# Values of the first lot in the output banks, two more groups rounded on GpSimd, and an identity turned ahead of TensorE's first work

**Profiler page.** The page is one execution under the profiler, slowest core; times in us unless marked ns, Lnnn a source line. Parts: engine busy times, 40 slices in busy tenths (PEclk is TensorE's granted clock), DMA queues, the critical chain, the costliest instruction groups (busy, mean ns, idle before and its releaser), DMA issues.

```text
span 329.4 us, 14541 instructions
## 1 busy us (share of the span) xinstructions
PE 306.5 (93%) x5853; PEld 286.0 (87%) x5853; DVE 237.9 (72%) x828; ACT 198.2 (60%) x459; POOL 124.3 (38%) x181
## 2 busy tenths in 40 slices
PE   3999999999999999999999999999999889999940
PEld 3789899989999999999999999988899579999940
DVE  3866568778777877878788787799767388777740
ACT  4856755665566565755666556664569766667510
POOL 2717121323223132331323313235554246745543
PEclk9999999999999999999999999999999999999995
DMA  6999500100010010001001000001101101100000
GB/s 205 313 314 375 216 13 4 34 3 20 5 34 20 2 38 2 20 18 20 21 2 36 18 5 21 2 18 29 26 27 26 27 8 35 41 28 16 28 18 16
DMA packets 11697, 17.32 MB, mean 53 GB/s; under 512 B 1488, under 2 KB 7792, under 8 KB 11120
## 3 DMA queue, kind: packets, MB, share of 16 engines
q1 hardware_dynamic: 10096, 13.22, 12.8%
q0 software_dynamic: 1536, 3.17, 3.2%
HBM read 10.05 MB, written 6.33 MB: 50 GB/s over the span
## 4 chain that ended last, share of the span: by engine, by line
PE 89%; issue 3%; DVE 2%; POOL 2%; ACT 2%; DMA 1%; POOLq 0%; ACTq 0%; SPq 0%; DVEq 0%
PE ps_p L1260 30%; PE ps_p L1492 10%; PE ps_m L1409 9%; PE ps_o L1512 9%; PE ps_o L1326 6%; PE ps_o L1339 5%; PE ps_s L1303 4%; PE ps_t L1403 4%; PE ps_t L1315 4%; PE ps_m L1355 2%; PE ps_t L1355 2%; POOL out_dram L552 1%; PE ps_s L1254 1%; DMA w_full<-in_L_attn_w_qkv_dram 1%; DVE expo L1190 1%
## 5 line engine op out<-in xcount | busy, mean ns | idle before, releaser
L451 POOL TENSOR_TENSOR og<-num,rden 128x512 f32<-128x512 f32 x32 | 33.6, 1049 | 126.7 <-DVE num L796 126.7
L582 ACT ACTIVATE expo<-ps_p 128x512 f32<-128x512 f32 x64 | 38.4, 600 | 51.4 <-PE ps_p L1260 51.4
L769 DVE SCALAR_TENSOR_TENSOR qk<-expo,relu 128x512 f32<-128x512 f32 x64 | 44.2, 708 | 15.0 <-ACT relu L583 14.8
L1260 PE MATMUL ps_p<-xt_hi,w_hi 128*128 128x256 f32 x128 | 40.4, 316 | 2.0 <-DVE w_lo L1033 2.0
L1492 PE MATMUL ps_p<-xt_all,w_now 128*128 (+1 forms) x312 | 41.4, 277 | 0.7 <-ACT xt_all L664 0.6
L1492 PEld LDWEIGHTS ps_p<-xt_all,w_now 128*128 128x128 f32 x312 | 37.8, 192 | 1.4 <-ACT w_now L657 0.8
L583 ACT ACTIVATE relu<-ps_p 128x512 f32<-128x512 f32 x64 | 38.6, 603 | 0.0
L1260 PE MATMUL ps_p<-xt_hi,w_lo 128*128 128x256 f32 x128 | 37.1, 290 | 0.0
L1260 PE MATMUL ps_p<-xt_lo,w_hi 128*128 128x256 f32 x128 | 37.0, 289 | 0.0
L588 ACT ACTIVATE v<-ps_p 128x512 f32<-128x512 f32 x32 | 19.2, 599 | 25.1 <-PE ps_p L1260 23.2
L1260 PE MATMUL ps_p<-w_hi,xt_hi 128*128 128x256 f32 (+1 forms) x96 | 33.5, 349 | 0.3 <-ACT relu L583 0.2
(11 more groups left out here) (211 smaller groups left out, 840.4 us busy)
## 6 DMA issues: line engine op xcount, KB each, us to landing
lots<-rows_all SPq DMA_DIRECT2D x4, 1032.0 KB, 10.4
w_tab<-in_L_ffn_W_dram SPq DMA_DIRECT2D x1, 2048.0 KB, 10.8
x_in<-in_L_attn_x_dram SPq DMA_DIRECT2D x8, 128.0 KB, 3.0
w_full<-in_L_attn_w_qkv_dram SPq DMA_DIRECT2D x8, 128.0 KB, 3.2
x_res<-in_L_attn_x_dram SPq DMA_DIRECT2D x16, 64.0 KB, 1.9
w_full<-in_L_attn_w_qkv_dram SPq DMA_DIRECT2D x2, 256.0 KB, 4.5
w_full<-in_L_attn_w_gate_dram SPq DMA_DIRECT2D x2, 256.0 KB, 4.8
wo<-in_L_attn_w_out_dram SPq DMA_DIRECT2D x1, 512.0 KB, 5.6
```

The lines of the kernel that those rows point to most:

```text
L451: nc.gpsimd.tensor_tensor(og[:], num[:], rden[:].broadcast_to([P, 2 * LOT, HD]), ALU.mult).then_inc(og_ready, 1)
L582: nc.scalar.activation(expo[f % 2][:], ps_p[f % 2][:], ACT.Exp)
L769: nc.vector.scalar_tensor_tensor(qk[:, LOT * g + f, :, :, :].rearrange("p a b t -> p (a b t)"), expo[f % 2][:], 1.0, relu[f % 2][:], ALU.m ...
L1260: last = nc.tensor.matmul(dst, lhs, rhs, start=(i == 0), stop=(i == 2))
```

**Old kernel.**

| what | us |
|---|---|
| median of 3 runs | 330.11 (329.92 to 330.69) |
| profiled execution, its own time | 331.11 |
| its span in the profile | 329.4 |
| TensorE busy | 306.5 (93%) |
| VectorE busy | 237.9 (72%) |
| ScalarE busy | 198.2 (60%) |
| GpSimd busy | 124.3 (38%) |
| share of TensorE in the chain of waits | 89% |

**Task.**

```python
qkv = (x @ w_qkv).reshape(b, t, 3, H, D)
q, k, v = (qkv[:, :, 0], qkv[:, :, 1], qkv[:, :, 2])
gate = jax.nn.sigmoid((x @ w_gate).reshape(b, t, H, D))
q = jax.nn.elu(q) + 1.0
k = jax.nn.elu(k) + 1.0
k_cum = jnp.cumsum(k, axis=1)
kv = jnp.cumsum(k[..., None, :] * v[..., :, None], axis=1)
numerator = jnp.einsum('bthj,bthij->bthi', q, kv)
denominator = jnp.einsum('bthj,bthj->bth', q, k_cum)
out = numerator / (denominator[..., None] + 1e-06)
out = out * gate
x = _layernorm(x + out.reshape(b, t, H * D) @ w_out)
# then, per row, the two experts picked by h = int(x[0] + x[1]) mod 8
y = jnp.maximum(x_flat @ W1e + b1e, 0.0) @ W2e + b2e
```

**Modification.** GpSimd rounds groups 2 and 3 as well as 4 to 7, and ScalarE only groups 0 and 1. In the first lot, values are projected into the output banks `ps_o`, which nothing uses yet, and gates wait for the last reads of `ps_p`; ScalarE copies the turned keys between the two gates. The first lot's queries and keys go through a function of their own, which does the matmuls on the high half of the weights ahead of the wait for the low half. TensorE turns the identity six times ahead of the first turning of `x` and five times behind it; the results are not read. VectorE makes the low halves in another order, with the first mask ahead of the last two. The wait for `wo` moves to the first use of `wo`. Beside what is shown, one semaphore has a new name.

```diff
@@ -315,7 +315,7 @@
 
         ROUND = tuple((g, b) for g in range(2) for b in range(B))
 
-        W_ORDER = (0, 1, 4, 6, 2, 3, 5, 7)
+        ROUNDED = (4, 6, 2, 3, 5, 7)
 
         def within(i, below):
 
@@ -416,9 +416,9 @@
             for b in range(B):
                 nc.gpsimd.memset(v1[b][:, :, HD:VW], 1.0).then_inc(ones_set, 1)
 
-            for i in (4, 6, 5, 7):
-                pool.wait_ge(w_in[i], 16)
-                nc.gpsimd.tensor_copy(w_hi[:, i, :], w_full[:, i, :]).then_inc(w_hi_vg_ready, 1)
+            for i in ROUNDED:
+                pool.wait_ge(w_in[i], 32 if i < GROUPS else 16)
+                nc.gpsimd.tensor_copy(w_hi[:, i, :], w_full[:, i, :]).then_inc(w_hi_late_ready, 1)
 
             nc.gpsimd.memset(ones_bf[:], 1.0).then_inc(route_fill, 1)
             pool.wait_ge(route_fill, 1)
@@ -582,11 +582,12 @@
                 nc.scalar.activation(expo[f % 2][:], ps_p[f % 2][:], ACT.Exp)
                 nc.scalar.activation(relu[f % 2][:], ps_p[f % 2][:], ACT.Relu).then_inc(exp_done, 1)
 
-            def values(lot, g, b):
+            def values(lot, g, b, bank=None):
 
                 act.wait_ge(pe_v, 2 * lot + b + 1)
                 nc.scalar.activation(v1[b][:, 8 * g:8 * g + 8, 0:HD],
-                                     ps_p[b][:].rearrange("p (h d) -> p h d", d=HD), ACT.Copy).then_inc(v_ready, 1)
+                                     (bank if bank is not None else ps_p[b])[:, :].rearrange("p (h d) -> p h d", d=HD),
+                                     ACT.Copy).then_inc(v_ready, 1)
 
             def gates(lot, g, b):
 
@@ -633,14 +634,12 @@
             weights(1)
             for f in range(LOT):
                 exps(0, f)
-                if f % 2:
-                    weights(2 + f // 2)
             act.wait_ge(ones_set, 2)
             for b in range(B):
-                values(0, 0, b)
-            for b in range(B):
-                gates(0, 0, b)
+                values(0, 0, b, ps_o[b])
+            gates(0, 0, 0)
             keys(0)
+            gates(0, 0, 1)
             act_registers = [act.alloc_register(f"act_plan{i}") for i in range(2)]
 
             def experts_of(words, i):
@@ -1029,7 +1028,7 @@
 
             def low_weights(i):
 
-                dve.wait_ge(*((w_hi_ready, i + 1) if i < GROUPS else (w_hi_vg_ready, (4, 6, 5, 7).index(i) + 1)))
+                dve.wait_ge(*((w_hi_ready, i + 1) if i < 2 else (w_hi_late_ready, ROUNDED.index(i) + 1)))
                 nc.vector.tensor_tensor(w_lo[:, i, :], w_full[:, i, :], w_hi[:, i, :].bitcast(F32), ALU.subtract).then_inc(w_ready, 1)
 
             dve.wait_ge(consts, 2)
@@ -1040,17 +1039,17 @@
             low_weights(0)
             low_weights(1)
             rows(0, 0, 0)
+            low_weights(4)
             rows(0, 0, 1)
-            low_weights(4)
+            low_weights(6)
             rows(0, 0, 2)
-            low_weights(6)
+            low_weights(2)
             rows(0, 0, 3)
-            low_weights(2)
             low_weights(3)
             dve.wait_ge(causal_set, 1)
+            mask(0, 0)
             low_weights(5)
             low_weights(7)
-            mask(0, 0)
             for r in range(NR):
                 if r == 1:
                     dve.wait_ge(route_consts, 15)
@@ -1279,11 +1278,11 @@
                                  [(hi, rows[0]), (hi, rows[1]), (lo, rows[0])])
                 last.then_inc(pe_qk, 1)
 
-            def project(r, b, w, turned, cols):
+            def project(r, b, w, turned, cols, bank=None):
 
                 hi, lo = w_hi[:, w, cols], w_lo[:, w, cols]
                 x_hi, x_lo = (t[r % 2][:, b, turned:turned + P] for t in (xt_hi, xt_lo))
-                return three(ps_p[b][:, cols], [(x_hi, hi), (x_hi, lo), (x_lo, hi)])
+                return three((bank if bank is not None else ps_p[b])[:, cols], [(x_hi, hi), (x_hi, lo), (x_lo, hi)])
 
             def project_v(lot, g, b):
                 pe.wait_ge(exp_done, 4 * lot + 3 + b)
@@ -1439,6 +1438,8 @@
                     turn_k(u + 1, m, g, 1)
                     if m >= 3:
                         rank(m - 3, u + 1)
+                    if m == 2:
+                        pe.wait_ge(wo_in, 16)
                     if m >= 2:
                         project_out(m - 2, r - 1, g)
                     if ahead:
@@ -1536,22 +1537,49 @@
                                         b2_by_tile[part, 4 * a:4 * a + 4, :].rearrange("p t d -> p (t d)"),
                                         start=True, stop=True).then_inc(bias_made, 1)
 
+            def project_first(f):
+
+                pe.wait_ge(w_hi_ready, f // 2 + 1)
+                if f >= 2:
+                    pe.wait_ge(exp_done, f - 1)
+                for low in range(2):
+                    if low:
+                        pe.wait_ge(w_ready, f // 2 + 1)
+                    for part in range(2):
+                        turned = HD if part and f >= 2 else 0
+                        x_hi, x_lo = (t[0][:, :, turned:turned + P] for t in (xt_hi, xt_lo))
+                        cols = slice(256 * part + P * (f % 2), 256 * part + P * (f % 2) + P)
+                        hi, lo = w_hi[:, f // 2, cols], w_lo[:, f // 2, cols]
+                        dst = ps_p[f % 2][:, 256 * part:256 * part + 256].rearrange("p (b t) -> p b t", b=B)
+                        for i, (lhs, rhs) in enumerate([(lo, x_hi)] if low else [(hi, x_hi), (hi, x_lo)]):
+                            last = nc.tensor.matmul(dst, lhs, rhs, start=not low and not part and i == 0, stop=low == 1,
+                                                    skip_group_check=True)
+                last.then_inc(pe_qk, 1)
+
+            def warm(count):
+                for i in range(count):
+                    nc.tensor.transpose(ps_t[:, 0:P], ident[:], ident[:])
+
             pe.wait_ge(consts, 1)
+            warm(6)
             turn_x(0)
+            warm(5)
+            pe.wait_ge(xt_ready, 1)
             for f in range(LOT):
-                pe.wait_ge(w_ready, f // 2 + 1)
-                project_qk(0, 0, 0, f)
+                project_first(f)
             pe.wait_ge(w_ready, 3)
             for b in range(B):
-                project_v(0, 0, b)
+                for swap in range(2):
+                    last = project(0, b, 4, HD * swap, slice(256 * swap, 256 * swap + 256), ps_o[b])
+                last.then_inc(pe_v, 1)
             pe.wait_ge(w_ready, 4)
             for b in range(B):
-                project_gate(0, 0, b)
-            pe.wait_ge(wo_in, 16)
+                pe.wait_ge(exp_done, 3 + b)
+                project(0, b, 6, 0, slice(0, 512)).then_inc(pe_g, 1)
             turn_k(0, 0, 0, 0)
             scores(0, 0)
             pe.wait_ge(ktok_ready, 1)
-            pe.wait_ge(v_ready, 1)
+            pe.wait_ge(v_ready, 2)
             sum_kv(0, 0, 0, True).then_inc(pe_kv_first, 1)
             pe.wait_ge(pe_kv_first, 1)
             sum_kv(0, 0, 1, True).then_inc(pe_kv, 1)
```

More of the change, by code:

```diff
@@ L267, in build @@
         filled = sem("filled")
-        w_hi_ready, w_hi_vg_ready = sem("w_hi_ready"), sem("w_hi_vg_ready")
+        w_hi_ready, w_hi_late_ready = sem("w_hi_ready"), sem("w_hi_late_ready")
         w_ready = sem("w_ready")
```

**After the run.** The kernel needs nearly the same time, 0.32% more.

The kernel became slower: 331.87 us against 330.68 us before (medians of 22 runs each), a ratio of 1.0032 with a 95% interval of 1.0019 to 1.0045.

A forecast was written before the change was run, and what follows sets the result against it. TensorE, busy 93% with 89% of the chain of waits, was taken as the limit through most of the span; opening gains of 1.4 + 0.5 + 0.7 less 0.3 made 2.3 us, kept to the end: 327.7 us, range 326.7 to 329.0.

The forecast's parts named there:

- ending the wait for the low halves: Opening projection: no wait for the weights' low half, 0.70 us behind the high; exponentials begin at 6.74 instead of 7.41, 0.67 us.
- the exponentials would then follow each other at 1.06 us: ScalarE in the opening: without the 0.63 us rounding between exponentials, the last begins at 9.9 instead of 11.35, gaining 1.4 us.
- values in free banks, and keys copied ahead of one gate: Opening: TensorE projects values while ScalarE still works, keys are copied earlier; about 0.5 us for half of that wait and copy.
- The charge of 0.3 us for GpSimd's roundings beside VectorE: Opening: a loss of 0.3 us set against the gains, for GpSimd's two more roundings running beside VectorE.
- TensorE's earlier full pace: Opening: turned identities keep TensorE busy before data arrives; matmuls may reach 0.28 us instead of 0.41 sooner, worth about 0.7 us.
- the prediction's sum: Gain up to the first summed products of keys and values, at 16.39 us before: 1.4 + 0.5 + 0.7 - 0.3 = 2.3 us.
- the TensorE-bound rest keeps whatever the opening gains: Behind the opening: everything shifts with the first sums of keys by values, so the rest should keep the 2.3 us.
- The way named for a slower time: Opening: late roundings hold back VectorE's low halves and first mask, so it ends later, at 331.0 us; slower had chance 0.03.

**Why the prediction was wrong.**

The prediction was 327.7 us (326.7 to 329.0), faster, with 0.87 on that. The kernel took 331.87 us against 330.68, slower by 0.32% (0.19% to 0.45%). The main cause of the loss is where TensorE's instruction stream is now broken. Its instructions arrive in pieces, one packet of 16,384 bytes for every 256 of its records in the trace. 19 more instructions in the opening moved every later one, and the ends of some pieces fell where TensorE reaches them sooner than the next piece can be used. The number that shows it: the change with one turning of the identity instead of eleven took 330.56 us, and with ten more put into a stretch in which TensorE waits anyway 332.00 us. Ten turnings alone, added to the kernel before, took 332.62 us against 330.80.

- *That ending the wait for the low halves would start ScalarE's exponentials 0.67 us earlier* was right in kind: they began at 6.96 us instead of 7.41, 0.45 us earlier, though the load before the second rounding let that begin 0.3 us later in this execution.
- *That the exponentials would then follow each other at 1.06 us, so that the last begins 1.4 us earlier,* was wrong: the last waited for VectorE and began at 10.93 instead of 11.35, 0.42 us earlier.
- *That values in free banks, and keys copied ahead of one gate, are worth about 0.5 us* gave nothing at the end of the opening. TensorE was done with its projections at 13.56 instead of 15.21 us, but then waited 1.08 us for VectorE; and from the turning of the keys to the first sums of keys by values it took 1.35 us, before 1.34.
- *The charge of 0.3 us for GpSimd's roundings beside VectorE* is the term that was mis-sized. VectorE's subtractions and joinings of 128x512, both of whose operands lie in SBUF, took 1.09 us beside the roundings and 0.68 us without, and five of the six steps from the first joining to the last were 1.02 us apart instead of 0.61: 5 x 0.41 = 2.05 us. About 0.6 us of that the kernel before paid too (one of these operations took 1.09 us there and one 0.89), so it is about 1.4 us more, where 0.3 was charged. The row of six roundings, 6.12 us without a pause, covered all but the end of VectorE's chain. With two of them put back on ScalarE, the operations in GpSimd's pause took 0.68 us again, and VectorE's chain was 0.60 us shorter. The Trainium skill has the rule, in "SBUF — State Buffer", section "Who interferes with whom": a VectorE instruction with two SBUF inputs contends with a GpSimd instruction that reads SBUF. This case's traces agree, by the 1.09 and 0.68 us.
- *That TensorE's earlier full pace is worth about 0.7 us* was about right in size at one step, but bought nothing here. The pace did come earlier, at 5.12 us instead of 10.92. Yet with one turning instead of eleven, where it came at 11.05 us, the first sums began at 15.85 us, with eleven at 15.98: in that execution a load had landed 0.9 us sooner, which made up for the pace. Where both the load and the pace were early, with two roundings put back on ScalarE, VectorE's joinings began at 7.33 us, against 7.97 with an early load alone and 8.06 with the early pace alone. Each of these is one execution.
- So the first sums came 0.41 us earlier in the profile, where the prediction's sum said 2.3.
- *That the TensorE-bound rest keeps whatever the opening gains* was the step that turned the sign. TensorE was 0.85 us ahead of before at 70 us, then paused 1.04 us there (0.49 before) and 0.27 us near 114 us (none before), and was level. With the opening 1.33 us earlier still, by two roundings put back on ScalarE and a load that came sooner, the kernel took 331.90 us, the same: it paused for 0.78 us at 27.76 and 0.39 us at 34.61, then for 1.32 us at 71 and 0.54 us near 114 us. Against a piece that is not there yet, coming earlier buys waiting.
- *The way named for a slower time, late roundings that hold VectorE back until the opening ends later than before,* was half right: VectorE was held back, but the opening still ended earlier, and the time was lost behind it.

The mechanism in numbers: 48 packets of 16,384 bytes on the queue of instructions, and all pauses of TensorE over 0.15 us between 20 and 120 us that no other engine ended stand at one place in each 256 of its records (193 or 194 past a multiple). At the first 47 of these places in each of six traces, TensorE went on no sooner than 1.19 us after the packet of that number had landed, and at every such pause 1.19 to 1.43 us after. At the pause near 70 us, the packet begins 2.03 us before TensorE runs out in the kernel before, 1.47 us in the changed one; TensorE went on 2.52 and 2.51 us after that begin. The Trainium skill says of this, in "Runtime: NRT & Kernel Launch", section "Instruction fetch mechanics", that instructions are refilled in 16 KiB blocks of 256, and that the cost of a block's boundary is "mostly hidden". The traces agree on the blocks; at these places the cost was not hidden, by up to 1.32 us.

What stays open: what decides when a packet is asked for, and how much of the loss of each single run lies at which pause, since each kernel has one trace and its runs scatter by 2 to 3 us. No run moved the stream by any other amount than about twenty instructions. Of the 0.6 us by which the changed kernel's span is longer, the pauses to 115 us bring it level. About 0.2 us more is lost at two later ends, at 157 and 199 us, where the packet had landed 1.26 and 1.24 us ahead (before: 1.68 and 2.10). The rest comes at 244 and 252 us, at no such end, and no run isolated it.

**What to carry to other kernels.**

On an engine with a long straight stream of short instructions, a handful added at the start is not free even where the engine is idle: it moves all later ends of the fetched pieces, so look in the timeline for idle time ended by "issue", compare its place in the program in both traces, and before judging a change of a few tenths of a per cent, time it also with a few idle-time instructions more or fewer. Work given to GpSimd must be priced by what VectorE does in that window: with two SBUF operands on VectorE, each operation of either engine took 1.02 us here instead of 0.61 and 0.63. And an engine's gain early on is only a gain if nothing behind it comes at its own time, as the packets of instructions did.

**What was not expected of the hardware.**

- At the end of a piece near 70 us TensorE goes on 1.2 to 1.4 us after its packet of 16,384 bytes has landed, in all six traces, and a packet takes 0.96 to 1.46 us to land there; so it must be begun 2.2 to 2.8 us ahead of its use at this place, and the changed kernel gave it 1.5.
- Beside GpSimd's roundings, VectorE (1.02 us from start to start) and GpSimd (1.02 us each) run in step, one operation of each in every 1.02 us. Without the other VectorE takes 0.61 us from start to start, and GpSimd 1.25 / 2 = 0.63 us (its first two roundings with the turnings alone, where VectorE is idle for all but the last 0.1 us). A pair takes less than the sum of the two, 1.24 us.
